# A first chunk with another order: TensorE's opening work, W's splits and the pair sums rearranged in a bilinear recommender kernel

### Which function is being tuned?

```python
e = stack([tbl_k[ids[:, k]] for k in range(40)], axis=1)            # 2048 x 40 x 32
iidx, jidx = triu_indices(40, k=1)                                  # 780 pairs
z = einsum('bpd,pde,bpe->bp', e[:, iidx], bilinear_matrices, e[:, jidx])
h = concatenate([z, dense_ctx], axis=1)
h = maximum(h @ W_top1 + b_top1, 0)
h = maximum(h @ W_top2 + b_top2, 0)
y = h @ W_top3
```

### Which lines change?

TensorE's opening order changes: ids of block 1 are spread between the first look-ups, block 0 is turned earlier, block 1 and block 2 are turned at steps 1 and 2 of chunk 0 and not ahead of it. One-hots are built two fields at a time. `rep` shrinks from 1024 to 160 columns, its load goes behind that of `ident`, and the spread rows of blocks 0 and 1 use two other PSUM banks. Of W's pieces one is split ahead of chunk 0 (before: six), and the rest follow in bunches, the last after step 48 (before: 28). Sums of chunk 0 run in bursts of two. In later chunks `load_s(c, 4)` goes ahead of two loads of ids.

```diff
-RAW_LEAD = 3
+RAW_LEAD = 4
+FIRST_BURST = 2
+REP = PER * P + EMB
-SPLIT_START = 6
+SPLIT_START = 1
-for g in (1, 3, 5, 6, 7, 8, 9, 9, 10, 11, 12, 13, 15, 16, 18, 19, 21, 23, 25, 28):
+for g in (0, 1, 2, 2, 2, 2, 2, 6, 6, 6, 6, 11, 11, 11, 17, 17, 24, 34, 36, 36, 36, 42, 44, 46, 48):
     SPLIT_AFTER[g] += 1
-FIRST_TURN_STEP = {3: 3, 4: 7, 5: 12, 6: 18, 7: 25, 8: 33, 9: 37}
+FIRST_TURN_STEP = {1: 1, 2: 2, 3: 3, 4: 7, 5: 12, 6: 18, 7: 25, 8: 33, 9: 37}
+SPREAD_BESIDE = {FIRST_TURN_STEP[n]: n for n in range(1, HOT + 1)}
...
             sp.dma_start(picks[:, :], t_pick)
+            sp.dma_start(ident[:, :], t_ident)
             sp.dma_start(rep_raw, t_rep)
-            sp.dma_start(ident[:, :], t_ident)
...
                 if c > 0:
+                    load_s(c, 4)
                     if not last:
                         load_qp(c + 1, 0)
                         load_qp(c + 1, 1)
-                    load_s(c, 4)
...
             def spread_rows(n, part):
-                bank = z_ps if n < HOT else mlp_ps
+                bank = t_ps[:, 1, 2 * part:2 * part + 2, :]... if n < HOT else mlp_ps
...
-                    if step % BURST == 1 and step > BURST:
-                        for g in range(step - BURST - 1, step - 1):
+                    burst = FIRST_BURST if first else BURST
+                    if step % burst == 1 and step > burst:
+                        for g in range(step - burst - 1, step - 1):
                             sum_pairs(c, g, first)
...
-            for b in range(HOT):
-                if b > 0: pe.wait_ge(oh_built, b * PER)
-                spread_ids(b, 0, q_spread)
-                if b > 0: pe.wait_ge(ways_kept, b)
-                spread_ids(b, 1, way_spread)
-                if b > 0:
-                    pe.wait_ge(consts_in, 2 * FULL)
-                    turn(0, b - 1, first=True)
-                pe.wait_ge(hot_split, b + 1)
-                for f in range(b * PER, (b + 1) * PER):
-                    look_up(0, f, first=True)
-            for part in range(2): spread_rows(0, part)
-            turn(0, 1)
-            for part in range(2): spread_rows(1, part)
-            turn(0, HOT)
+            for w, done in enumerate((q_spread, way_spread)): spread_ids(0, w, done)
+            pe.wait_ge(hot_split, 1)
+            for f in range(2): look_up(0, f, first=True)
+            spread_ids(1, 1, way_spread)
+            for f in range(2, PER): look_up(0, f, first=True)
+            spread_ids(1, 0, q_spread)
+            pe.wait_ge(picks_in, FULL)
+            turn(0, 0, first=True)
+            pe.wait_ge(hot_split, 2)
+            for f in range(PER, PER + 2): look_up(0, f, first=True)
+            for part in range(2): spread_rows(0, part)
+            for f in range(PER + 2, 2 * PER): look_up(0, f, first=True)
+            pe.wait_ge(ident_in, FULL)
             chunk(0, 0, first=True)
...
-            def build_first(f):
+            def build_first(k):
...
-                    last = nc.vector.tensor_scalar(oh_first[:, f, t, :], t_ps[:, 0, f % PER, :], ...)
+                    last = nc.vector.tensor_scalar(oh_first[:, 2 * k:2 * k + 2, t, :], t_ps[:, 0, 2 * k % PER:2 * k % PER + 2, :], ...)
```

More of the change, by code:

```diff
@@ L110 @@
 TURN_STEP = {4: 2, 5: 6, 6: 12, 7: 20, 8: 28, 9: 36}
-FIRST_TURN_STEP = {3: 3, 4: 7, 5: 12, 6: 18, 7: 25, 8: 33, 9: 37}
-SPREAD_AFTER = {at + part + 1: (n, part) for n, at in {2: -1, **FIRST_TURN_STEP}.items() for part in range(2)}
+FIRST_TURN_STEP = {1: 1, 2: 2, 3: 3, 4: 7, 5: 12, 6: 18, 7: 25, 8: 33, 9: 37}
+SPREAD_AFTER = {at + part + 1: (n, part) for n, at in FIRST_TURN_STEP.items() if n > HOT for part in range(2)}
 NEXT_TURN_STEP = {0: 38, 1: 48, 2: 50, 3: 54}
+SPREAD_BESIDE = {FIRST_TURN_STEP[n]: n for n in range(1, HOT + 1)}
 def turns_at(step, first, last):
@@ L216, in build_tower @@
         spread = X[0:ROWS_OF_IDS, X_SLOTS - 4:, :].rearrange("p s b -> p (s b)").bitcast(F16).rearrange("p (r b) -> p r b", b=P)
-        rep = S[:, S_RING - 1, :, :].rearrange("p a b -> p (a b)").rearrange("p (a h m) -> p a h m", a=PER, h=2)
-        rep_raw = prod[:, PROD_RING - 1, :, :].rearrange("p a b -> p (a b)")
+        rep = S[:, S_RING - 1, :, :].rearrange("p a b -> p (a b)")[:, 0:REP]
+        rep_raw = prod[:, PROD_RING - 1, :, :].rearrange("p a b -> p (a b)")[:, 0:REP]
         t_ps = ctx.enter_context(nc.psum_tensor("t_ps", [P, 2, PER, CHUNK], F32))
@@ L233, in build_tower @@
         cols_in = sem("cols_in")
-        consts_in = sem("consts_in")
+        picks_in = sem("picks_in")
+        ident_in = sem("ident_in")
         hot_in = [sem(f"hot_in{b}") for b in range(HOT)]
@@ L334, in _ @@
             sp.sem_inc(y_free, 1)
-            sp.dma_start(picks[:, :], t_pick).then_inc(consts_in, FULL)
+            sp.dma_start(picks[:, :], t_pick).then_inc(picks_in, FULL)
+            sp.dma_start(ident[:, :], t_ident).then_inc(ident_in, FULL)
             sp.dma_start(rep_raw, t_rep).then_inc(rep_in, FULL)
-            sp.dma_start(ident[:, :], t_ident).then_inc(consts_in, FULL)
             sp.wait_ge(qp_made, 2)
@@ L433, in spread_ids @@
             def spread_ids(b, w, done):
+                if b > 0:
+                    if w == 0:
+                        pe.wait_ge(oh_built, b * PER)
+                    else:
+                        pe.wait_ge(ways_kept, b)
                 for r in range(b * PER * BT, (b + 1) * PER * BT):
@@ L440, in spread_rows @@
             def spread_rows(n, part):
-                bank = z_ps if n < HOT else mlp_ps
+                bank = t_ps[:, 1, 2 * part:2 * part + 2, :].rearrange("p a b -> p (a b)") if n < HOT else mlp_ps
                 pe.wait_ge(tails, n + 1)
-                if n or part:
+                if n == 0:
+                    pe.wait_ge(rep_made, 1)
+                elif n < HOT:
+                    pe.wait_ge(s_made, 2 * (n - 1) + part + 1)
+                else:
                     pe.wait_ge(s_made, 2 * n + part)
-                else:
-                    pe.wait_ge(rep_made, 1)
                 for a in range(2):
                     for h in range(2):
-                        last = pe.matmul(bank[:, a * CHUNK:(a + 1) * CHUNK], rep[:, 2 * part + a, h, :], HL[:, n % HL_RING, h, :],
+                        at = (PER - 1 - 2 * part - a) * P + (1 - h) * EMB
+                        last = pe.matmul(bank[:, a * CHUNK:(a + 1) * CHUNK], rep[:, at:at + P], HL[:, n % HL_RING, h, :],
                                          start=(h == 0), stop=(h == 1))
@@ L524, in chunk @@
                         turn(c + ahead, n)
+                    if first and step in SPREAD_BESIDE and SPREAD_BESIDE[step] < HOT:
+                        for part in range(2):
+                            spread_rows(SPREAD_BESIDE[step], part)
                     if step in LOOK_UP_STEP and not last:
@@ L527, in chunk @@
                     transform(c, step, par, first)
+                    if first and step in SPREAD_BESIDE and SPREAD_BESIDE[step] >= HOT:
+                        for part in range(2):
+                            spread_rows(SPREAD_BESIDE[step], part)
                     if first and step in SPREAD_AFTER:
@@ L564, in _ @@
             pe.wait_ge(qp_made, 2)
-            for b in range(HOT):
-                if b > 0:
-                    pe.wait_ge(oh_built, b * PER)
-                spread_ids(b, 0, q_spread)
-                if b > 0:
-                    pe.wait_ge(ways_kept, b)
-                spread_ids(b, 1, way_spread)
-                if b > 0:
-                    pe.wait_ge(consts_in, 2 * FULL)
-                    turn(0, b - 1, first=True)
-                pe.wait_ge(hot_split, b + 1)
-                for f in range(b * PER, (b + 1) * PER):
-                    look_up(0, f, first=True)
+            for w, done in enumerate((q_spread, way_spread)):
+                spread_ids(0, w, done)
+            pe.wait_ge(hot_split, 1)
+            for f in range(2):
+                look_up(0, f, first=True)
+            spread_ids(1, 1, way_spread)
+            for f in range(2, PER):
+                look_up(0, f, first=True)
+            spread_ids(1, 0, q_spread)
+            pe.wait_ge(picks_in, FULL)
+            turn(0, 0, first=True)
+            pe.wait_ge(hot_split, 2)
+            for f in range(PER, PER + 2):
+                look_up(0, f, first=True)
             for part in range(2):
                 spread_rows(0, part)
-            turn(0, 1)
-            for part in range(2):
-                spread_rows(1, part)
-            turn(0, HOT)
+            for f in range(PER + 2, 2 * PER):
+                look_up(0, f, first=True)
+            pe.wait_ge(ident_in, FULL)
             chunk(0, 0, first=True)
@@ L629, in keep_spread @@
             def keep_spread(n, part):
-                bank, slot = z_ps if n < HOT else mlp_ps, FIRST_S_SLOT[n]
+                bank = t_ps[:, 1, 2 * part:2 * part + 2, :].rearrange("p a b -> p (a b)") if n < HOT else mlp_ps[:, :]
+                slot = FIRST_S_SLOT[n]
```

(43 more changed lines are left out.)

### Where does the old version spend its time?

The page is one execution under the profiler, slowest core; times in us unless marked ns, Lnnn a source line. Parts: engine busy times, 40 slices in busy tenths (PEclk is TensorE's granted clock), DMA queues, the critical chain, the costliest instruction groups (busy, mean ns, idle before and its releaser), DMA issues.

```text
span 737.0 us, 15551 instructions
## 1 busy us (share of the span) xinstructions
PE 673.5 (91%) x6272; PEld 496.0 (67%) x6272; DVE 591.3 (80%) x608; ACT 221.8 (30%) x484; POOL 490.5 (67%) x516
## 2 busy tenths in 40 slices
PE   5577789899998999899998999899998999899998
PEld 5444556567766777567766777567776777587775
DVE  6698978778887788787887788887887788867884
ACT  5564623114321414214331324214331224111101
POOL 5777777777767777677767777677767777674000
PEclk9696989999999999999999999999999999999999
DMA  7352252462436343453426334463335434352210
GB/s 200 106 125 65 67 157 67 137 174 72 130 98 178 99 115 101 143 154 94 119 81 185 107 101 129 124 167 101 95 103 170 124 100 127 113 136 71 69 44 1
DMA packets 78055, 83.79 MB, mean 114 GB/s; under 512 B 16648, under 2 KB 62480, under 8 KB 77984
## 3 DMA queue, kind: packets, MB, share of 16 engines
q1 hardware_dynamic: 59200, 66.87, 28.8%
q0 software_dynamic: 16384, 8.42, 8.0%
q10 hardware_dynamic: 2400, 7.51, 3.7%
HBM read 64.31 MB, written 18.42 MB: 112 GB/s over the span
## 4 chain that ended last, share of the span: by engine, by line
PE 65%; DVE 18%; issue 9%; ACT 4%; DMA 3%; SPq 1%; DVEq 0%; ACTq 0%
PE z_ps L480 25%; PE t_ps L466 21%; DVE prod L765 14%; PE mlp_ps L500 9%; PE hot_ps L429 3%; DVE W L729 2%; PE turn_ps L415 2%; DVE picked L751 2%; DMA ident<-in_ident 1%; ACT HL L627 1%; ACT X L621 1%; DMA s_rows<-HL 1%; PE turn_ps L412 1%; PE mlp_ps L515 1%; PE hot_ps L515 1%
## 5 line engine op out<-in xcount | busy, mean ns | idle before, releaser
L389 POOL DMA_INDIRECT E<-in_tbl,idx x512 | 490.3, 958 | 183.9 <-issue 152.7
L765 DVE TENSOR_TENSOR prod<-t_ps,X 128x1024 f32<-128x1024 f32 (+1 forms) x440 | 501.9, 1171 | 65.4 <-PE t_ps L466 48.6
L466 PE MATMUL t_ps<-S,W 128*128 128x256 f32 x1680 | 285.9, 302 | 44.1 <-DVE prod L765 40.5
L466 PEld LDWEIGHTS t_ps<-S,W 128*128 128x128 f32 x1680 | 226.4, 192 | 106.7 <-DVE prod L765 76.4
L480 PE MATMUL z_ps<-prod,picks 128*32 128x256 f32 x3360 | 219.9, 392 | 0.0
L480 PEld LDWEIGHTS z_ps<-prod,picks 128*32 128x32 f32 x3360 | 105.5, 112 | 75.1 <-issue 6.9
L500 PE MATMUL mlp_ps<-z,stage 128*128 128x256 f32 x392 | 93.1, 379 | 0.0
L621 ACT ACTIVATE X<-turn_ps 128x256 f32<-128x256 f32 x80 | 30.6, 383 | 177.9 <-PE turn_ps L415 169.6
L734 DVE TENSOR_TENSOR HL<-X,HL 128x256 fp32r<-128x256 f32 x80 | 34.3, 428 | 60.1 <-ACT HL L627 59.6
L500 PEld LDWEIGHTS mlp_ps<-z,stage 128*128 128x128 f32 x392 | 70.6, 190 | 7.6
L651 ACT ACTIVATE z<-z_ps 128x256 f32<-128x256 f32 x48 | 18.3, 381 | 114.0 <-PE z_ps L480 113.7
(11 more groups left out here) (48 smaller groups left out, 205.0 us busy)
## 6 DMA issues: line engine op xcount, KB each, us to landing
S<-s_rows SPq DMA_DIRECT2D x280, 128.0 KB
s_rows<-HL SPq DMA_DIRECT2D x70, 256.0 KB
E<-in_tbl,idx POOLq DMA_INDIRECT x512
qp<-qp_rows SPq DMA_DIRECT2D x28, 256.0 KB
stage<-in_m ACTq DMA_DIRECT2D x26, 240.0 KB, 4.0
stage<-in_w SPq DMA_DIRECT2D x1, 1792.0 KB, 7.8
z<-in_hot ACTq DMA_DIRECT2D x2, 512.0 KB, 5.3
dense<-in_dense SPq DMA_DIRECT2D x8, 128.0 KB
```

The costliest lines, as they stand in the source:

```text
L389: pool.indirect_dma_start(out=E[:, e % E_RING, bt, s * EMB:(s + 1) * EMB], out_offset=None, in_=tables[f], in_offset=bass.IndirectOffsetOn ...
L466: last = pe.matmul(t_ps[:, (g + par) % 2, a, :], W[:, end - P:end], S[:, slot, a, :], start=True, stop=True)
L765: nc.vector.tensor_tensor(prod[:, g % PROD_RING, 0:size, :], t_ps[:, (g + par) % 2, 0:size, :], X[:, x_slot(m, par), :].unsqueeze(1).broad ...
```

### How long did it take before?

| what | value |
|---|---|
| median of 3 runs | 739.11 us (738.51 to 739.77) |
| the profiled execution's own time | 738.76 us |
| its span | 737.0 us |
| TensorE busy | 673.5 us (91%) |
| VectorE busy | 591.3 us (80%) |
| GpSimd busy | 490.5 us (67%) |
| ScalarE busy | 221.8 us (30%) |
| VectorE busy from 30 to 100 us | 60.2 us of 70 |
| TensorE's granted clock, 20 to 30 us / 60 to 70 us / 200 to 300 us | 0.58 / 0.67 / 1.00 |

### What was predicted before the run?

Chunk 0 was taken as bound mostly by VectorE, later chunks keeping their pace. 8.5 us gained, 9 lost, 2 back, or 8 to 11 gained if the store overtakes the loads; weighed, 3.6 us less: 735.5 us, range 727.5 to 741.5.

### Did it help?

| | before | after |
|---|---|---|
| median | 739.32 us (4 runs, 738.51 to 739.77) | 756.47 us (4 runs, 754.80 to 757.72) |
| the profiled execution's own time | 738.76 us | 754.80 us |
| its span | 737.0 us | 753.0 us |

A forecast was written before the change was run, and what follows sets the result against it.

The forecast's parts named there:

- The late last split: Step 50's tail: top weights load after the last split, block 0's store queues behind them, VectorE stands about 9 us.
- Step 37 near 100 us: Chunk 0: step 37's product comes near 100 us for 111.0, with four splits still to do.
- 3.5 us of the opening's gain real: Kernel's start: first product at about 20 us for 29.8, but splits and tails only deferred, some 3.5 us real.
- The late splits' 3.5 us: Chunk 0, steps 37 to 50: four remaining splits cost about 3.5 us, step 50 near 123 us for 131.4.
- the 2 us of the last steps: End of chunk 0: some 2 us come back in the last steps, whose sums are shorter.
- The rival: Step 50: the stall is 10 us and TensorE's clock falls behind it, ending at 742 us; slower had chance 0.21.

### Why was the prediction wrong?

The change made the kernel slower by 2.26%, 756.47 us for 739.32, and the cause is the new schedule of W's splits, VectorE's instructions that make the 26 pieces of W ready: with the old schedule put back and all else left changed, the kernel took 736.65 us, 0.45% less than the kernel before beside it. The schedule costs twice: bunches of splits held back work that TensorE needed, and the late last split left VectorE standing 10.49 us at step 50.

- **The late last split: right in mechanism, a little short in size.** I had foreseen that the top weights, loaded only after the last split, now behind step 48, go out just ahead of the store that frees step 50's buffer, and priced VectorE's wait at about 9 us. It was 10.49 us. Moving one split of the kernel before from step 28 to step 48 cost 11.1 us and brought the same wait (9.89 us); loading the weights from ScalarE's queue, so that the store goes out earlier, cut it to 0.82 us and the time to 748.53 us.
- **Step 37 near 100 us: this step failed.** It came at 113.86 us, later than the 110.97 of before, and with it the gain fell that was to pay for the wait. (I had summed 8.5 us; 11 us gained at step 37 less 3.5 for the four splits behind it are 7.5.) I had counted on bunches "at waits" to fill about half of VectorE's idle time. Instead they made more of it: VectorE did 68.2 us of work from 20 to 110 us, where it had done 74.5. It took its program in order: the five, four, three and two splits behind steps 2, 6, 11 and 17 stand ahead of the next block's tail, VectorE's part of the rows that TensorE spreads. The tail of block 4 ran at 53.85 us, behind four splits, though ScalarE had kept its head by 50.65. So TensorE stood for tails 15.5 us and not 4.2, and then VectorE for TensorE (3.17 us ahead of step 10's product). Single splits in place of these bunches brought step 37 to 104.96 us and the kernel to 748.36 us. The bunches are thus 8.9 of the 13.9 us by which step 37 missed; even without them the kernel was 1.2% slower than before.
- **3.5 us of the opening's gain real: failed too.** I had put the first product at about 20 us for 29.8 and called 3.5 us of that real, the rest being splits and tails that were only deferred. The first product came at 21.87 us, but step 3's at 41.76 us for 37.20. With the early bunches undone step 3's came at 36.52, 0.7 us ahead of before and with fewer splits done. The turns of blocks 1 and 2 left the path to the first product and came back as waits of VectorE between the first products: 3.09 us for TensorE and 4.08 us for a piece of W on ScalarE, which stood behind ScalarE's copies of block 2.
- **The late splits' 3.5 us held, the 2 us of the last steps came by half.** From step 37 to step 49, with four splits still to do, the change took 21.5 us for 17.9, which is the price that I had put. From step 50 to 54, whose sums were to be shorter, it took 7.0 us for 8.1, so that 1.1 came back. Chunk 1's start took it again: 7.0 us from step 54 to step 3 of chunk 1 for 5.8, with 2.3 us of waiting for S, the spread rows, whose stores and reads had all been pushed back.
- **The rival.** I had the other side end at 742 us by a stall of 10 us and a lower clock of TensorE behind it. Both came: TensorE stood from 138.3 to 148.6 us, the granted clock was 0.50 (1.2 GHz) from 142.7 to 152.9 us, and the first sums behind the stall took 1.94 us for 16 matmuls, where the last ahead of it took 1.07. But the stall was only 1.5 us longer than I had priced, and most of the miss is the gain that never came.

The two causes nearly add up: undoing the early bunches saves 8.1 us and loading the weights from ScalarE's queue 7.9, 16.0 of the 19.8 us between the change and the kernel with the old schedule. That the missing 3.8 us are the late splits' own place and the weights' loads on chunk 0's end is likely, but no run tried it alone. The gain that is left with the old schedule is 3.6 us by the medians, of which the two traces show 1.2. Of these, 0.7 had come by the end of chunk 0, where the sums in bursts of two or TensorE's clock (0.50 in the kernel before from 134.3 to 137.7 us, 1.00 here) can be the reason, and 0.55 by the earlier load of block 4's rows in chunk 1. No part of it was run alone, and where the rest arises is open.

### What carries over to other kernels?

Before work is moved into an engine's wait, read in its program what stands behind it: work put ahead of the instruction that the other engine is waiting for lengthens the wait that it was to fill. And before the last of a series is moved later, follow everything that is released by its completion, here a transfer of 2.3 MB just ahead of a store that the next stage needs. A chunk that starts 8 us earlier has gained nothing until a later step comes earlier too.

### What did the runs show of the hardware?

- A second queue didn't keep small transfers out of a large one's way. With the top weights issued by ScalarE and the store by SyncE, the 256 KB store needed about 9.6 us (137.18 to 146.78), as it had behind them in one queue (136.90 to 146.60); undisturbed, a store and the wait for it took 2.0 us (127.70 to 129.71 before). A 128 KB read that went out 0.27 us ahead of the weights was in about 2 us later (134.41 to 136.5, landings taken in the order of issue); three more, issued up to 1.1 us behind the weights' first load, took until 145.50. The Trainium skill says in DMA: Bandwidth & Descriptors, section "Issuing engines are not separate DMA queues", that transfers of the scalar, sync and gpsimd engines run on the same 16 DMA engines and interleave whichever engine started them; this trace agrees, and the 1,792 KB load itself took 11.1 us so and 8.6 in the change.
- The place of one 1.15 us instruction of VectorE, moved from step 28 to step 48, was worth 11.1 us of 740: its completion released the loads of 2.3 MB.
